# Relation tables beside a scatter: VectorE parts instead of TensorE, an unrolled second pass, and a fused exponent

**Profiler page.** One profiled execution on the slowest core, in us unless ns is written; L12 is line 12 of the kernel. 1 busy time (PEld: TensorE's weight loads), 2 busy tenths in 40 slices (PEclk: granted clock), 3 DMA queues, 4 the chain that ended last, 5 costly groups with the idle time before them and its releaser, 6 DMA issues. The chain is left out here.

```text
span 7224.5 us, 76506 instructions
## 1 busy us (share of the span) xinstructions
PE 5231.8 (72%) x21589; PEld 3552.3 (49%) x21589; DVE 4189.8 (58%) x6678; ACT 2279.4 (32%) x4039; POOL 1424.1 (20%) x1466
## 2 busy tenths in 40 slices
PE   0222778879788779989869769849946777667976
PEld 0000344444444456668757547738833333336754
DVE  6200389974899832232278354211139999997857
ACT  0000211112111123322256213312226777765621
POOL 0677066640566500001100000020020000000000
PEclk9755888989899879999989889879978888888988
DMA  1111433345333510003342002245634444433200
GB/s 27 27 37 36 190 106 101 111 88 228 124 107 106 97 26 9 17 2 113 111 127 94 13 12 59 92 127 183 183 104 147 155 154 156 151 109 116 84 13 18
DMA packets 379948, 679.56 MB, mean 94 GB/s; under 512 B 94754, under 2 KB 306907, under 8 KB 372156
## 3 DMA queue, kind: packets, MB, share of 16 engines
q1 hardware_dynamic: 304364, 519.11, 22.0%
q0 software_dynamic: 75344, 157.40, 8.3%
HBM read 503.61 MB, written 172.62 MB: 94 GB/s over the span
## 5 line engine op out<-in xcount | busy, mean ns | idle before, releaser
L605 POOL DMA_INDIRECT sum_rows_in<-rel_table,rel_row x880 | 843.3, 958 | 444.9 <-issue 235.7
L629 DVE TENSOR_SCALAR sum_hot_cell<-x_nodes 128x1500 bf16<-128x1500 f16 (+1 forms) x880 | 892.2, 1014 | 1.8 <-issue 1.8
L683 PE MATMUL ps<-sum_hot_cell,sum_hot_src 128*128 128x500 bf16 x2640 | 771.8, 398 | 150.6 <-issue 85.1
L1793 PE MATMUL ps<-att_ring,acc 125*65 125x500 f32 x1000 | 601.8, 688 | 307.1 <-DVE att_ring L1615 307.0
L552 PE MATMUL ps<-rel_diag,rel_xt 128*128 128x512 f32 x800 | 436.4, 694 | 406.8 <-ACT rel_stage L511 179.4
L688 PE MATMUL ps<-sum_rows_in,sum_hot 128*128 128x256 f32 x1760 | 596.9, 419 | 62.2 <-issue 58.6
L1801 PE MATMUL ps<-acc,att_ring 125*125 125x257 f32 x2500 | 565.3, 389 | 73.8 <-DVE att_ring L1615 46.4
L1731 ACT ACTIVATE att_ring<-att_ring,att_src 125x625 f32<-125x625 f32 x750 | 545.5, 804 | 125.2 <-DVE att_ring L1596 125.2
L1596 DVE TENSOR_TENSOR att_ring<-att_ring,att_rows 125x3125 f32<-125x3125 f32 (+1 forms) x162 | 512.6, 3170 | 95.3 <-ACT att_ring L1690 94.7
L1690 ACT ACTIVATE att_ring<-att_rows,att_src 125x625 f32<-125x625 f32 x750 | 547.7, 804 | 31.9 <-PE ps L1801 30.9
L1801 PEld LDWEIGHTS ps<-acc,att_ring 125*125 125x125 f32 x2500 | 478.6, 192 | 157.8 <-DVE att_ring L1615 59.4
(11 more groups left out here) (434 smaller groups left out, 7911.9 us busy)
## 6 DMA issues: line engine op xcount, KB each, us to landing
att_cell<-cells SPq DMA_DIRECT2D x150, 781.2 KB, 4.7
att_masks<-masks SPq DMA_DIRECT2D x150, 762.9 KB
rel_table<-rel_stage SPq DMA_DIRECT2D x50, 2048.0 KB, 6.3
ffn_w<-in_L_ffn_W SPq DMA_DIRECT2D x64, 1024.0 KB, 7.1
sum_cell<-cells SPq DMA_DIRECT2D x125, 156.2 KB, 5.5
sage_cell<-cells SPq DMA_DIRECT2D x125, 156.2 KB, 2.2
masks<-sum_stage POOLq DMA_DIRECT2D x25, 762.9 KB, 11.9
sum_rows_in<-rel_table,rel_row POOLq DMA_INDIRECT x880
```

What stands on the lines that cost most here:

```text
L605: pool.indirect_dma_start(rows_in[:, b, u, :], None, table, bass.IndirectOffsetOnAxis(rows[:, k:k + 1], 0)).then_inc(gathered[b], 16)
L629: dve.tensor_scalar(hot_cell[:, b, u, :], K.columns[:, :, 0:CW], K.cell[:, k], None, ALU.is_equal).then_inc(s_hot, 1)
L683: pe.matmul(K.ps[:, bass.ds(side * 4 + j, 1), 0:BW].rearrange("p a n -> p (a n)"), hot_src[:, b, u, :], hot_cell[:, b, u, j * BW:(j + 1) * ...
L1793: pe.matmul(K.ps[0:W, side, 0:BAND], node_rows[s][0:NPT, h, :], ring[0:NPT, b % RB, v, 0:BAND], start=s == 0, stop=s == NT - 1).then_inc(s ...
```

**Timings so far.**

| what | value |
|---|---|
| median of three runs | 7236.09 us |
| profiled execution: its own time / its span | 7226.2 us / 7224.5 us |
| busy: TensorE / VectorE / ScalarE / GpSimd | 72% / 58% / 32% / 20% |
| scatter, 392 indirect stores: mean of one / first to last start | 1016 ns / 205.1 to 728.7 us |
| last table store begun, first pass / second pass | 900.9 us / 1832.7 us |
| reload of the scattered records begun | 908.6 us |
| last attention: TensorE's sums, busy of the stretch 6470 to 6900 us | 281.3 us |
| last attention: ScalarE's ReLU and exponent parts | 92.1 us and 90.9 us |

**Task.**

```python
def _rel_graph_conv_bdd(x, src, dst, etype, norm, w, loop_w, bias):   # w: (16, 128, 2, 2)
    xs = x[src].reshape(e, 128, 2)
    msg = jnp.einsum('ebi,ebio->ebo', xs, w[etype]).reshape(e, -1) * norm
    return jax.ops.segment_sum(msg, dst, num_segments=n) + bias + x @ loop_w
h = relu(_rel_graph_conv_bdd(layernorm(x), ..., w1, loop_w1, b1))
out = _rel_graph_conv_bdd(h, ..., w2, loop_w2, b2)

# attention, per head
e = leaky_relu((xw @ a_src)[src] + (xw @ a_dst)[dst], 0.2)
ex = exp(e - segment_max(e, dst)[dst]);  alpha = ex / segment_sum(ex, dst)[dst]
out = segment_sum(alpha[:, None] * xw[src], dst)
```

**Patch.** The first tables get a function of their own, `first_tables`: VectorE multiplies and adds with weights copied to every partition, in seven parts per tile; TensorE keeps only the transposes and the product with `loop_w`. `relation_tables` serves the second pass only; its loop over tiles is written out, the bank sets become three pairs, and each of the five staging slots has a semaphore of its own. In attention with one head the ReLU on ScalarE is replaced by a sum of the two rows once per five blocks and one add-and-max per part on VectorE.

```diff
+def first_tables(K, tag, w_name, loop_name, scatter):
+    SLOTS, PARTS = 4, 7
+    ends = [D // 2 * h // PARTS for h in range(PARTS + 1)]
...
+            sp.dma_start(w_all[:, :, :, :, :].rearrange("p r b i o -> p (r b i o)"),
+                         K.inp[w_name].rearrange("r b i o -> (r b i o)").partition_broadcast(P)).then_inc(w_loaded, 16)
...
+            for t in range(NT):
+                u = t % SLOTS
...
+                for h in range(PARTS):
+                    n = t * PARTS + h
+                    of, many = slice(ends[h], ends[h + 1]), ends[h + 1] - ends[h]
+                    here, other = stage[:, u, :, of, :], odd[:, :, 0:many, :]
+                    first, second = (pairs[:, of, i].unsqueeze(1).unsqueeze(3).to_broadcast([P, R, many, 2]) for i in range(2))
+                    dve.tensor_tensor(here, w_all[:, :, of, 0, :], first, ALU.mult).then_inc(s_even, 1)
+                    if n > 0:
+                        dve.wait_ge(s_made, n)
+                    dve.tensor_tensor(other, w_all[:, :, of, 1, :], second, ALU.mult).then_inc(s_odd, 1)
+                    dve.wait_ge(s_even, n + 1)
+                    dve.wait_ge(s_odd, n + 1)
+                    dve.tensor_tensor(here, here, other, ALU.add).then_inc(s_made, 1)
...
 def relation_tables(...):            # second pass only
-            with sp.Fori(0, NT // UN) as it:
-                for u in range(UN):
-                    sp.dma_start(K.rel_table[bass.ds(t * P, P), :, :]..., stage[:, u]...).then_inc(s_stored, 16)
-                hold(sp, s_stored, (it + 1) * (UN * 16))
-                sp.sem_inc(s_free, 1)
+            for t in range(NT):
+                u = t % UN
+                sp.dma_start(K.rel_table[t * P:(t + 1) * P, :, :]..., stage[:, u]...).then_inc(s_stored[u], 16)
...
 def dense_attention(...):
+    fused = not across               # one head
...
+                if fused and b % UN == 0:
+                    link(dve.tensor_tensor(both[0:NPT, :], rows[0:NPT, r % 2, 0, :], rows[0:NPT, r % 2, 1, :], ALU.add))
+                for u in range(UN if fused else 0):
+                    if b >= RB:
+                        dve.wait_ge(s_mm, ((b - RB) * UN + u + 1) * MM)
+                    dve.scalar_tensor_tensor(out=ring[0:NPT, b % RB, u, :], in0=both[0:NPT, :], scalar=src8[0:NPT, t, h:h + 1],
+                                             in1=rows[0:NPT, r % 2, 1, :], op0=ALU.add, op1=ALU.max).then_inc(s_w, 1)
...
-            bend(0)
-            bend(1)
+            if not fused:
+                bend(0)
+                bend(1)
```

More of the change, by code:

```diff
@@ L375, in relation_tables @@
     with Phase(nc, tag) as ph:
-        loaded, prep, dchain = ph.sem("loaded"), ph.sem("prep"), ph.sem("dchain")
+        loaded, prep, step = ph.sem("loaded"), ph.sem("prep"), ph.sem("step")
         s_pre, s_tr, s_xt, s_mm = ph.sem("pre"), ph.sem("tr"), ph.sem("xt"), ph.sem("mm")
-        ev_act, ev_dve, s_stored = ph.sem("ev_act"), ph.sem("ev_dve"), ph.sem("stored")
+        ev_act, ev_dve = ph.sem("ev_act"), ph.sem("ev_dve")
+        s_stored = [ph.sem(f"stored{u}") for u in range(UN)]
         w_rel = ph.sb("w_rel", [P, DC, R, 2])
@@ L387, in relation_tables @@
         stats, mv = ph.sb("stats", [P, NT, 6]), ph.sb("mv", [P, NT, 2])
-        s_var, s_rstd, s_free = ph.sem("var"), ph.sem("rstd"), ph.sem("free")
+        s_var, s_rstd = ph.sem("var"), ph.sem("rstd")
         if scatter is not None:
@@ L391, in relation_tables, with bank, by_bank @@
         block = ph.block()
[L393 to L396, removed]
+        PAIRS, SETS = R // 4, 3
+        STEPS = PAIRS + 1
+        ps_t, ps_loop = K.ps[:, 0, 0:D], K.ps[:, 1, 0:D]
+        def bank(n, c):
+            return K.ps[:, 2 + n % SETS * 2 + c, :]
+        def by_bank(n, c):
+            return bank(n, c).rearrange("p (r f) -> p r f", r=4)
         @block.sync
@@ L406, in _ @@
             sp.dma_start(bias[:, :], K.inp["L0_gnn_b1"].partition_broadcast(P)).then_inc(loaded, 16)
-            start(sp, s_free)
-            with sp.Fori(0, NT // UN) as it:
-                for u in range(UN):
[L410 to L414, removed]
-                hold(sp, s_stored, (it + 1) * (UN * 16))
-                sp.sem_inc(s_free, 1)
-            sp.wait_ge(s_stored, NT * 16)
+            for t in range(NT):
+                u = t % UN
+                sp.wait_ge(ev_act, (t + 1) * PAIRS)
+                sp.wait_ge(ev_dve, (t + 1) * STEPS)
+                sp.dma_start(K.rel_table[t * P:(t + 1) * P, :, :].rearrange("p r f -> p (r f)"),
+                             stage[:, u, :, :, :].rearrange("p r c f -> p (r c f)")).then_inc(s_stored[u], 16)
+            for u in range(UN):
+                sp.wait_ge(s_stored[u], NT // UN * 16)
             if scatter is not None:
@@ L423, in _ @@
         def _(dve):
-            start(dve, ev_dve)
             link = Chain(dve, prep)
@@ L451, in _, with rows, evict @@
                 dve.wait_ge(s_var, 2)
[L453 to L483, removed]
+            turn = Chain(dve, step)
+            def rows(t):
+                u = t % UN
+                if t >= UN:
+                    dve.wait_ge(s_tr, t - UN + 1)
+                pre(dve, turn, t, u, xin[:, u, :], mv, bias).then_inc(s_pre, 1)
+            def evict(t):
+                u = t % UN
+                if t >= UN:
+                    dve.wait_ge(s_stored[u], t // UN * 16)
+                for p in range(PAIRS):
+                    dve.wait_ge(s_mm, t * STEPS + p + 1)
+                    dve.tensor_copy(stage[:, u, p * 4:p * 4 + 4, 1, :], by_bank(t * PAIRS + p, 1)).then_inc(ev_dve, 1)
+                dve.wait_ge(s_mm, (t + 1) * STEPS)
+                dve.tensor_copy(K.loop_out[:, t, :], ps_loop).then_inc(ev_dve, 1)
+            rows(0)
+            rows(1)
+            for t in range(NT):
+                evict(t)
+                if t + 2 < NT:
+                    rows(t + 2)
         @block.scalar
         def _(act):
-            start(act, s_xt, ev_act)
             if norm:
@@ L490, in _, with turned @@
                 act.sqrt(mv[:, :, 1], mv[:, :, 1]).then_inc(s_rstd, 1)
[L492 to L512, removed]
+            def turned(t):
+                act.wait_ge(s_tr, t + 1)
+                if t >= UN:
+                    act.wait_ge(s_mm, (t - UN + 1) * STEPS)
+                act.copy(xt[:, t % UN, :, :], ps_t.rearrange("p (c f) -> p c f", c=DC)).then_inc(s_xt, 1)
+            turned(0)
+            for t in range(NT):
+                u = t % UN
+                if t >= UN:
+                    act.wait_ge(s_stored[u], t // UN * 16)
+                for p in range(PAIRS):
+                    act.wait_ge(s_mm, t * STEPS + p + 1)
+                    act.copy(stage[:, u, p * 4:p * 4 + 4, 0, :], by_bank(t * PAIRS + p, 0)).then_inc(ev_act, 1)
+                    if p == 1 and t + 1 < NT:
+                        turned(t + 1)
         if scatter is not None:
@@ L524, in _, with turn_rows @@
         def _(pe):
-            start(pe, s_mm)
             pe.wait_ge(prep, 7 + DC)
             pe.wait_ge(loaded, 64)
[L529 to L533, removed]
+            def turn_rows(t):
+                pe.wait_ge(s_pre, t + 1)
+                if t > 0:
+                    pe.wait_ge(s_xt, t)
                 for c in range(DC):
-                    mm = pe.transpose(ps_t[u % 2][:, c * P:(c + 1) * P], xin[:, u, c * P:(c + 1) * P], K.ident[:, :])
+                    mm = pe.transpose(ps_t[:, c * P:(c + 1) * P], xin[:, t % UN, c * P:(c + 1) * P], K.ident[:, :])
@@ L536, in turn_rows @@
                 mm.then_inc(s_tr, 1)
[L538 to L554, removed]
+            turn_rows(0)
@@ L555, in _ @@
+            for t in range(NT):
+                pe.wait_ge(s_xt, t + 1)
+                for p in range(PAIRS):
+                    n = t * PAIRS + p
+                    if n >= SETS:
+                        before, q = divmod(n - SETS, PAIRS)
+                        pe.wait_ge(ev_act, n - SETS + 1)
+                        pe.wait_ge(ev_dve, before * STEPS + q + 1)
                     for c in range(DC):
-                        mm = pe.matmul(K.ps[:, 6, 0:D], xt[:, u, c, :], w_loop[:, c, :], start=c == 0, stop=c == DC - 1)
+                        mm = pe.matmul(bank(n, c), xt[:, t % UN, c, :],
+                                       diag[:, c, p * 4:p * 4 + 4, :].rearrange("p r f -> p (r f)"), start=True, stop=True)
@@ L557, in _, with ps_t, ps_loop, write @@
                     mm.then_inc(s_mm, 1)
+                    if p == 1 and t + 1 < NT:
+                        turn_rows(t + 1)
+                if t > 0:
+                    pe.wait_ge(ev_dve, t * STEPS)
+                for c in range(DC):
+                    mm = pe.matmul(ps_loop, xt[:, t % UN, c, :], w_loop[:, c, :], start=c == 0, stop=c == DC - 1)
+                mm.then_inc(s_mm, 1)
+def first_tables(K, tag, w_name, loop_name, scatter):
+    nc = K.nc
+    SLOTS, PARTS = 4, 7
```

(128 more changed lines are left out.)

**Effect.** New time over old: 0.9714, so faster.

The changed kernel takes 7031.37 us (median of four runs, 7016.95 to 7038.37), the one before 7233.7 us; the ratio is 0.9714, 95% interval 0.9693 to 0.9735. The profiled execution took 7016.95 us with a span of 7015.3 us, 209 us less than the span before.

| stage | before, us | after, us | difference, us |
|---|---|---|---|
| first tables and scatter | 704.0 | 560.4 | -143.6 |
| second tables | 252.2 | 224.6 | -27.6 |
| first one-head attention | 369.7 | 351.2 | -18.5 |
| last attention (second with one head) | 367.0 | 347.4 | -19.5 |
| four-head attention, for comparison | 1075.2 | 1075.4 | +0.2 |

A forecast was written before the change was run, and what follows sets the result against it. The prediction took the scatter to bound the first stage once its tables left TensorE, and TensorE to bound second tables and one-head attention. 7236 - 115 - 28 - 5 = 7088 us, between 7040 and 7165 us.

The forecast's parts named there:

- the largest term: First tables and scatter: tables move from TensorE to VectorE, so the scatter ends the stage; minus 115 us.
- the end of the first stage: First tables and scatter: last store issued near 765 us, drained near 787 us instead of tables ended at 902 us; minus 115 us.
- the one-head attention: Both one-head calls: TensorE bounds them, VectorE pays five short operations for one long; about minus 5 us for both.
- VectorE's tiles: First tables: VectorE takes 15.5 us a tile, 390 us for 25 tiles, ending near 620 us inside the scatter.
- The period of the scatter's stores: First stage: one store every 1.5 us while VectorE works, then every 1.27 us; last issue near 765 us.
- The rival: First tables: each of 525 parts waits some 0.83 us for GpSimd, kernel takes about 7355 us; slower had chance 0.05.
- The second tables: Second relation tables: unrolled, with a semaphore per slot, TensorE should stay full; about minus 28 us.

**Why the prediction was wrong: a drain sized too long and a wait given the wrong cause.**

The time was forecast as 7088 us (7040 to 7165), minus 148 us; it came to 7031 us, minus 202 us (209 us between the two profiled executions). The direction and the mechanism of the largest term held. Two terms fell short: the end of the first stage by 27 us, where the size was off, and the one-head attention by 33 us, where the cause was.

**Main cause: the first tables left TensorE, which crawls beside the scatter.** This stage got 143.6 us shorter, 704.0 to 560.4 us. With the tables put back on TensorE, in the unrolled form, it took 683.3 us, so 123 us of the gain are due to the engine that makes them. A tile then took 61.6 us beside the scatter, as in the kernel before, and about 8 us once TensorE had recovered. Eight unread matmuls of the same size added per tile beside the VectorE tables ran in at most 9.5 us; with VectorE's arithmetic then left out, a tile took 61.6 us again, TensorE's 22 matmul records coming 2.80 us apart on average, and the stage took 673.3 us. So what crawls is TensorE itself and not the handover of its results, and it crawls beside these stores while VectorE is idle, not while VectorE works. It is not the clock alone: the records of 512 columns took 1.01 us and those of 256 columns 0.58 us, and both came 2.80 us apart; the granted clock from 232 to 617 us was 0.58 there and 0.82 with VectorE busy, a factor of 1.4, while 16 records in 8.9 us against one every 2.80 us is a factor of five.

Which resource TensorE waits for, and what in VectorE's work frees it, stays open. With VectorE busy the stores were also further apart, 1.52 us instead of 1.33 us, and no run separates the two. No run left the scatter out either: that it is needed for the crawl rests on the second tables, the same matmuls without a scatter, which took about 8 us a tile. And the crawl outlasts the stores. In the kernel before the last store began at 728.7 us and the DMA share from 728 to 755 us was 0.00, yet TensorE made only eight matmul records in these 27 us; with the tables put back, and with VectorE idle, it recovered at 753 to 754 us as well.

**VectorE's tiles: right.** Forecast 15.5 us a tile and the end near 620 us; the 25 table stores came 16.0 us apart, the last at 617 us.

**The period of the scatter's stores: right.** Forecast 1.5 us while VectorE works and the last store near 765 us; it was 1.46 us and 758.8 us. With two long parts per tile instead of seven the stores came 2.2 to 2.4 us apart, one per operation, and each ended some 0.8 us after an operation's end; the stage took 107 us more. So the seven short parts matter, because a store waits for the VectorE operation in progress. The rival, that each of VectorE's operations also waits 0.83 us for GpSimd and the kernel gets slower, did not occur: parts of 576 elements took 0.75 to 0.76 us, and the long ones of 2,048 elements 2.29 us, as the multiplies of the kernel before did.

**The end of the stage: mis-sized, minus 115 us instead of minus 142 us.** The forecast put 22 us for the drain behind a last store near 765 us, and set that against tables that ended at 902 us. The reload of the scattered records began 7.8 us after the last store (758.8 to 766.6 us); and before it had begun at 908.6 us, not 902 us, as the last table store still had to land. So 14 of the 27 us are the drain, 7 the reload and 6 the last store. The forecast names no source for the 22 us. The 26 us that the trace of before shows between the last store and the tables' recovery at 754.8 us are no drain, with a DMA share of 0.00, but TensorE's late matmuls.

**The second tables: right in size, not for one reason alone.** Forecast minus 28 us, as TensorE would be kept full; minus 27.6 us. TensorE's waits ahead of its table matmuls fell from 16.5 to 0.5 us, which is the mechanism forecast. Some 6 us came with shorter matmuls, which the forecast did not name: 182.3 instead of 188.4 us of busy time, at a granted clock of 1.00 instead of 0.95.

**One-head attention: the step that failed, minus 5 us instead of minus 38 us.** It said that TensorE bounds these calls and that VectorE's 41.2 us of waits for ScalarE were "mostly pressure from TensorE behind". TensorE's blocks of 50 matmuls start 10.8 us apart when it is fed, but in the last call of the kernel before 17 of 24 intervals were over 11 us, with 14.5 us at each change of group (a group is five blocks); after, 9 were. ScalarE's queue held the ReLU parts, which wait for TensorE's last block of a group, ahead of the copies of that group's sums, and TensorE's next group waits for those copies (13.7 us in the call). With the ReLU parts put back on ScalarE the kernel took 7086.7 us; with only the copies put ahead of them 7048.8 us, both calls within 4 us of the fused ones, and 11.0 us at a change of group. So the gain came from the order in ScalarE's queue, and the fusion's shift of work was not needed for it. The forecast was right in part: with the copies ahead, 24.0 of VectorE's 42.7 us of waits for the ReLU parts stayed and cost nothing. What it missed is that TensorE, which it took for the bound, itself waited behind ScalarE's queue.

**What to carry to other kernels.**

When a stage crawls although no engine is busy, find out which engine's results come late before pricing the repair; here TensorE's did, and the work belonged elsewhere. Beside stores issued by GpSimd, cut VectorE's operations with two SBUF inputs short: seven parts instead of two were worth 107 us here. Before moving work off an engine whose results are late, look at what stands ahead of the wanted instruction in its queue: reordering two lines did here what a fused operation did.

**What the runs showed of the hardware that was not expected.**

TensorE's matmul records beside GpSimd's indirect stores came 2.80 us apart, for 256 and for 512 columns, with VectorE idle; with VectorE busy, 16 large records took at most 9.5 us. The slow pace went on for some 24 us after the last store. The stores themselves are slowed little meanwhile: with VectorE idle and eight matmuls per tile the 392 stores started from 205.2 to 725.6 us, 1.33 us each, where an undisturbed one takes 1.27 us.
